# Expert passes of a routed feed-forward layer: units of two tiles in place of groups of four

**Trace summary.** One profiled execution on the slowest core, in us unless ns is written; L12 is line 12 of the kernel. 1 busy time (PEld: TensorE's weight loads), 2 busy tenths in 40 slices (PEclk: granted clock), 3 DMA queues, 4 the chain that ended last, 5 costly groups with the idle time before them and its releaser, 6 DMA issues. The chain is left out here.

```text
span 929.6 us, 16130 instructions
## 1 busy us (share of the span) xinstructions
PE 674.8 (73%) x4427; PEld 446.2 (48%) x4428; DVE 436.7 (47%) x998; ACT 358.1 (39%) x789; POOL 417.6 (45%) x433
## 2 busy tenths in 40 slices
PE   3789999999986988987731387767762687776760
PEld 2224434434442655665530276656652566665660
DVE  1155765665576289998884033323231232332330
ACT  0044435345443455433320154444441354444430
POOL 2000000000000007777777267777777277777774
PEclk9999999999997999999955599899896798899985
DMA  9996778966900662222221345555451433434320
GB/s 179 195 186 111 138 125 143 183 125 123 178 1 1 106 158 79 76 77 76 77 79 65 105 130 161 162 149 164 145 159 47 127 96 94 113 95 111 94 76 6
DMA packets 118036, 104.96 MB, mean 113 GB/s; under 512 B 27390, under 2 KB 111813, under 8 KB 118008
## 3 DMA queue, kind: packets, MB, share of 16 engines
q1 hardware_dynamic: 99400, 74.26, 39.4%
q0 software_dynamic: 17808, 30.19, 9.6%
q10 hardware_dynamic: 800, 0.16, 0.2%
HBM read 70.96 MB, written 35.61 MB: 115 GB/s over the span
## 5 line engine op out<-in xcount | busy, mean ns | idle before, releaser
L1259 POOL DMA_INDIRECT routed_rows<-cx x143 | 139.5, 976 | 62.1 <-issue 39.6
L1263 POOL DMA_INDIRECT out_dram<-cx x143 | 140.4, 982 | 59.0 <-issue 41.1
L711 POOL DMA_INDIRECT routed_rows<-rows x128 | 131.5, 1027 | 76.6 <-issue 74.5
L1378 DVE TENSOR_TENSOR chid<-cgl,ch 128x512 f32<-128x512 f32 (+1 forms) x74 | 49.8, 672 | 193.2 <-ACT cgl L1302 193.0
L1431 PE MATMUL ct<-cst,cx 128*128 128x128 f32 x288 | 50.6, 300 | 121.7 <-DMA cx<-routed_rows 121.4
L702 POOL MEMSET nW<- 128x256 f32 x1 | 0.3, 311 | 304.2 <-POOLq L243 304.2
L449 PE MATMUL tok<-xb,M 128*64 128x512 f32 x512 | 122.9, 615 | 11.9 <-DMA xb<-in_x_dram 11.9
L1450 PE MATMUL cyp<-w3s,chT 128*128 x576 | 93.7, 311 | 10.3 <-issue 6.1
L1302 ACT ACTIVATE cgl<-ch,cx 128x128 f32<-128x128 f32 x288 | 82.3, 368 | 46.5 <-PE ch L1439 46.0
L1431 PEld LDWEIGHTS ct<-cst,cx 128*128 128x128 f32 x288 | 32.8, 148 | 133.7 <-DMA cx<-routed_rows 133.6
L1450 PEld LDWEIGHTS cyp<-w3s,chT 128*128 128x128 f32 x576 | 79.4, 213 | 25.7 <-issue 25.4
(11 more groups left out here) (226 smaller groups left out, 1119.6 us busy)
## 6 DMA issues: line engine op xcount, KB each, us to landing
cx<-routed_rows SPq DMA_DIRECT2D x288, 99.0 KB, 2.0
xb<-in_x_dram SPq DMA_DIRECT2D x32, 576.0 KB, 9.5
xb<-in_x_dram SPq DMA_DIRECT2D x32, 512.0 KB, 9.4
routed_rows<-pad SPq DMA_DIRECT2D x2, 1683.0 KB, 17.5
routed_rows<-cx POOLq DMA_INDIRECT x143
out_dram<-cx POOLq DMA_INDIRECT x143
xb<-in_x_dram SPq DMA_DIRECT2D x32, 64.0 KB, 9.1
w<-in_L_ffn_w_dram SPq DMA_DIRECT2D x4, 512.0 KB, 9.9
```

The source lines that it names most:

```text
L711: pool.indirect_dma_start(out=xs[0], out_offset=bass.IndirectOffsetOnAxis(ap=rows[r][:, t, SLOT:SLOT + 1].bitcast(U32), axis=0), in_=rows[ ...
L1259: pool.indirect_dma_start(out=xs[1], out_offset=bass.IndirectOffsetOnAxis(ap=xt[j][:, t, NEXT:NEXT + 1].bitcast(U32), axis=0), in_=xt[j][: ...
L1263: pool.indirect_dma_start(out=out_rows, out_offset=bass.IndirectOffsetOnAxis(ap=xt[j][:, t, ID:ID + 1].bitcast(U32), axis=0), in_=xt[j][:, ...
L1378: return dve.tensor_tensor(hid[:, k, :].rearrange("p (t h) -> p t h", h=HID)[:, ts, :], gl[:, k, :].rearrange("p (t h) -> p t h", h=HID)[: ...
```

**Timings so far.**

| | before |
|---|---|
| median of 3 runs | 932.77 us (932.01 to 932.86) |
| the profiled execution's own time | 931.38 us |
| its span | 929.6 us |
| mean granted clock of TensorE | 0.896 |
| PE busy | 674.8 us (73%) |
| DVE busy | 436.7 us (47%) |
| ACT busy | 358.1 us (39%) |
| POOL busy | 417.6 us (45%) |
| scatter of the first pass, L1259, on POOL | 143 times, 976 ns each |
| scatter of the second pass, L1263, on POOL | 143 times, 982 ns each |

**Task.**

```python
h = tok_embedding(x, W)
h = h + attn(layernorm(h), Wk, Wq, Wv, Wlr, blr, Ws, bs)
# the feed-forward layer, of xn = layernorm(h):
probs = softmax(xn @ gate_w + gate_b)
top_probs, top_idx = top_k(probs, 2)
top_probs = top_probs / sum(top_probs)
# for each token and each of its two experts e, with weight p:
h = h + p * ((silu(xn @ w1[e]) * (xn @ w2[e])) @ w3[e])
```

**Modification.** Groups of four tiles become units of two (GT), with 12 row buffers of two tiles in place of 6 of four, so the rows held are the same. First-layer products go to three banks in place of two and are issued one unit further ahead of the gate. In TensorE's order a step is now: transpose back unit n, first-layer products of unit n+2, load the second-layer offsets of unit n and the first-layer offsets of unit n+3, transpose in unit n+3, second-layer products of unit n. The special opening of each pass, in halves, is gone; each pass opens with the same step from n = -3.

```diff
--- before.py
+++ after.py
@@ -38,11 +38,11 @@
 PAD_ROW = NE * REGION
 NTILES = NTOK // 128 + NE
 LIVE_TILES = (NTOK + NE * 127) // 128
-GT = 4
+GT = 2
 GROUPS = NTILES // GT
-DEPTH = 6
+DEPTH = 12
 FIRST = 3
-TURNS = (GROUPS - 2 - FIRST) // DEPTH
+TURNS = (GROUPS - 3 - FIRST) // DEPTH
...
-        HP = [ps(f"ch{c}", a, (128, GT, 2 * HID)) for c in range(2)]
+        HP = [ps(f"ch{c}", a, (128, GT, 2 * HID)) for c in range(3)]
         YP = [ps(f"cyp{c}", a, (128, GT, 128)) for c in range(2)]
         x_in = [sem(f"c_in{j}") for j in range(DEPTH)]
-        x_first = sem("c_first")
         y_out = [sem(f"c_out{j}") for j in range(DEPTH)]
         s = {n: sem("c_" + n) for n in "T1 xT H gl hid T2 hT Y wy y go".split()}
         PASS = 16 * GT * (GROUPS // DEPTH)
         UNSENT = [16 * (NTILES - LIVE_TILES) if j == DEPTH - 1 else 0 for j in range(DEPTH)]
-        COUNT = GROUPS + 1
-        HALF = GT // 2
-        HALVES = [slice(h * HALF, (h + 1) * HALF) for h in range(2)]
-
-        class Group:
+
+        class Unit:
...
-                step.begin(pick, Group(pick, 0, 0))
-                for n in range(1, FIRST):
-                    step(Group(pick, 0, n))
+                for n in range(-3, FIRST):
+                    step(Unit(pick, 0, n), n + 1 < FIRST)
                 with step.eng.Fori(0, TURNS, 1) as it:
                     for u in range(DEPTH):
-                        step(Group(pick, it, FIRST + u))
-                for n in range(FIRST + TURNS * DEPTH, GROUPS + 1):
-                    step(Group(pick, 0, n))
+                        step(Unit(pick, it, FIRST + u), u + 1 < DEPTH)
+                for n in range(FIRST + TURNS * DEPTH, GROUPS):
+                    step(Unit(pick, 0, n), n + 1 < GROUPS)
...
+                def send(at, tiles=GT):
                     j = at.j
-                    if at.pick == 0:
-                        pool.indirect_dma_start(
-                            out=xs[1], out_offset=bass.IndirectOffsetOnAxis(ap=xt[j][:, t, NEXT:NEXT + 1].bitcast(U32), axis=0),
...
+                    with pool.Fori(0, GROUPS // DEPTH - 1, 1) as it:
                         for j in range(DEPTH):
-                            at = Group(pick, it, j)
...
+                        send(Unit(pick, 0, n), min(GT, LIVE_TILES - n * GT))
...
-                def step(at):
+                def step(at, follows):
                     if at.exists():
                         at.done(act, "T2")
                         at.back(2).done(act, "Y")
                         act.copy(hT[:, at.j % 2, :], T2B[:, :]).then_inc(s["hT"], 1)
                     nxt = at.back(-1)
                     if nxt.exists():
+                        k = nxt.j % 2
                         nxt.done(act, "H")
                         nxt.back(2).done(act, "hid")
-                        silu(nxt, slice(0, GT)).then_inc(s["gl"], 1)
-                    nxt = at.back(-2)
+                        for t in range(GT):
+                            last = act.activation(gl[:, k, t * HID:(t + 1) * HID], HP[nxt.j % 3][:, t, 0:HID], ACT.Silu,
+                                                  scale=xt[nxt.j][:, t, ROOT:ROOT + 1])
+                        last.then_inc(s["gl"], 1)
+                    nxt = at.back(-3)
                     if nxt.exists():
                         nxt.done(act, "T1")
                         nxt.back(2).done(act, "H")
                         act.copy(xT[:, nxt.j % 2, :], T1B[:, :]).then_inc(s["xT"], 1)
 
-                step.begin = begin
...
+                def step(at, follows):
                     nxt = at.back(-1)
                     if nxt.exists():
+                        k = nxt.j % 2
                         nxt.done(dve, "gl")
                         nxt.back(2).done(dve, "T2")
+                        dve.tensor_tensor(hid[:, k, :].rearrange("p (t h) -> p t h", h=HID),
+                                          gl[:, k, :].rearrange("p (t h) -> p t h", h=HID), HP[nxt.j % 3][:, :, HID:], ALU.mult
+                                          ).then_inc(s["hid"], 1)
+                    if at.exists():
+                        k = at.j % 2
+                        at.done(dve, "Y")
+                        w = xt[at.j][:, :, WT + at.pick:WT + at.pick + 1].to_broadcast([128, GT, D])
+                        acc = xt[at.j][:, :, ACC:ACC + D]
+                        part = wy[:, k, :].rearrange("p (t f) -> p t f", f=D)
+                        dve.tensor_tensor(part, YP[k][:, :, 0:D], w, ALU.mult).then_inc(s["wy"], 1)
+                        at.done(dve, "wy")
+                        dve.tensor_tensor(acc, acc, part, ALU.add).then_inc(s["y"], 1)
+
...
-                def step(at):
-                    last = at.back(1)
-                    if last.exists() and not (isinstance(last.it, int) and last.n == 0):
-                        cols = weights(0, last)
-                        last.done(pe, "hT")
-                        last.back(2).done(pe, "y")
-                        down(last, cols, every)
+                def step(at, follows):
                     if at.exists():
                         at.done(pe, "hid")
-                        last.done(pe, "hT")
-                        turn_back(at, every)
-                    nxt = at.back(-1)
-                    if nxt.exists():
-                        cols = weights(2, nxt)
-                        nxt.done(pe, "xT")
-                        nxt.back(2).done(pe, "hid")
-                        up(nxt, cols, every)
+                        at.back(1).done(pe, "hT")
+                        for t in range(GT):
+                            mm = pe.transpose(T2B[:, t * 128:(t + 1) * 128], hid[:, at.j % 2, t * 128:(t + 1) * 128], ident)
+                        mm.then_inc(s["T2"], 1)
                     nxt = at.back(-2)
                     if nxt.exists():
-                        nxt.loaded(pe)
+                        k = nxt.j % 2
+                        cols = ready.pop(nxt.n) if nxt.n in ready else weights(2, nxt)
+                        nxt.done(pe, "xT")
+                        nxt.back(3).done(pe, "hid")
+                        for t in range(GT):
+                            lhs = xT[:, k, t * 128:(t + 1) * 128]
+                            pe.matmul(HP[nxt.j % 3][:, t, :], lhs, w12h_f[:, bass.ds(cols[t], 2 * HID)], start=True, stop=False)
+                            mm = pe.matmul(HP[nxt.j % 3][:, t, :], lhs, w12l_f[:, bass.ds(cols[t], 2 * HID)], start=False, stop=True)
+                        mm.then_inc(s["H"], 1)
+                    if at.exists():
+                        down_cols = weights(0, at)
+                    nxt = at.back(-3)
+                    if nxt.exists():
+                        if follows:
+                            ready[nxt.n] = weights(2, nxt)
+                        nxt.landed(pe, x_in)
                         nxt.back(1).done(pe, "xT")
-                        turn_in(nxt, every)
-
-                step.begin = begin
+                        for t in range(GT):
+                            mm = pe.transpose(T1B[:, t * 128:(t + 1) * 128], xt[nxt.j][:, t, 0:2 * D], ident)
+                        mm.then_inc(s["T1"], 1)
+                    if at.exists():
+                        k = at.j % 2
+                        at.done(pe, "hT")
+                        at.back(2).done(pe, "wy")
+                        for t in range(GT):
+                            mm = pe.matmul(YP[k][:, t, :], hT[:, k, t * 128:(t + 1) * 128], w3s[:, bass.ds(down_cols[t], 128)],
+                                           start=True, stop=True)
+                        mm.then_inc(s["Y"], 1)
+
+                ready = {}
```

More of the change, by code:

```diff
@@ L1192, in back @@
             def back(self, k):
-                return Group(self.pick, self.it, self.n - k)
+                return Unit(self.pick, self.it, self.n - k)
             def exists(self):
@@ L1198, in done, with landed @@
             def done(self, eng, name):
[L1199 to L1209, removed]
+                if not isinstance(self.it, int) or self.n >= 0 or self.pick:
+                    eng.wait_ge(s[name], self.g + (1 + self.pick * GROUPS))
+            def landed(self, eng, sems, fewer=0):
+                count = (self.turn + 1) * 16 * GT - fewer
                 if not isinstance(self.it, int):
@@ L1213, in landed @@
                     eng.wait_ge(sems[self.j], count)
-            def loaded(self, eng):
-                early = 16 * HALF * (self.pick + 1) if self.j == 0 else 0
-                self.landed(eng, x_in, (self.turn + 1) * 16 * GT - early)
         def steps(step):
             for pick in range(PICKS):
-                step.begin(pick, Group(pick, 0, 0))
-                for n in range(1, FIRST):
-                    step(Group(pick, 0, n))
+                for n in range(-3, FIRST):
+                    step(Unit(pick, 0, n), n + 1 < FIRST)
                 with step.eng.Fori(0, TURNS, 1) as it:
                     for u in range(DEPTH):
```

(153 more changed lines are left out.)

**Forecast.** The prediction took GpSimd's row scatters to bound both expert passes. With the steady state unchanged, each pass's opening would gain 4 us less 1.3, net 2.7, or 5.4 us for both, giving 927.4 us, range 924 to 935.

**Outcome.** Run time went up by 5.6%.

The changed kernel took 984.78 us (median, 983.9 to 986.59) against 932.82 us of the kernel before on the same chip: a ratio of 1.0562, 95% interval 1.0544 to 1.0580. It is 52 us slower, and the prediction had 5 us faster.

What follows compares the result with a forecast made beforehand.

Steps and rivals of the forecast that it cites:

- GpSimd sets the pace in both passes: Both expert passes: GpSimd's row scatters, 0.97 us busy and 0.30 us apart, bound the time; 143 take 182 us per pass.
- The opening of each pass gains 2.7 us: Start of each pass: two-tile units remove 4 us of scatter waits, first scatter 1.3 us later; 5.4 us for both.
- 1.3 was put: Start of each pass: the first scatter was expected 1.3 us later, behind work of the second unit.
- The steady state holds, a unit takes 2.0 us: Steady state: gate, activations, transpose, copy and handing over take 2.0 us per unit, under two scatters' 2.55; no time change.
- Strongest way to slower: waits and register loads don't halve, a unit takes 2.65 us, 942 us: TensorE's order becomes the bound; 144 units lose 0.1 us each, 14 us less 5 gained; chance of slower 0.19.

**Why the prediction was wrong.**

**What set the measured time.** Each unit of two tiles makes TensorE fetch weight offsets from a table into registers by two loads, back to back in its own queue. A load took 0.55 us where the old load of four values took 0.33, and TensorE stood idle for 1.14 us per unit. A unit came to (748.57 - 538.24) / 142 scatters x 2 = 2.96 us, where GpSimd's two scatters need 2.55, and to 2.91 in the second pass (206.67 / 142 x 2). With the loads taken out of the steps, and with them the choice of expert, the kernel took 927.74 us, 0.6% under the kernel before. With as many loads in the same places, but each reading four values from a multiple of four entries (0.33 us), it took 929.77 us. The loads are the cause, and their length is enough of it.

In time that adds up as follows. With these short loads the scatters of the two passes stretched over 182.3 and 181.4 us, in the changed kernel over 210.3 and 206.7: 53 us more. The kernel before had 186.2 and 186.7, 9 us more than with short loads, 8 of them in its openings. That leaves 44 of the 52 us; 6 more are first scatters that come 3.2 us later in each pass, and 2 lie ahead of the passes and at the end.

**"GpSimd sets the pace in both passes": right for the kernel before and wrong for the one after.** TensorE took the pace over. Without the loads (927.74 us), and with one load of four values from a multiple of four for two units (929.85 us), GpSimd's wait between scatters is back at 0.30 us.

**"The opening of each pass gains 2.7 us": right in mechanism, too large.** The waits for the third and fifth tile, 4.0 us in the second pass, do vanish: with short loads its first five scatters follow at 1.28 us each. But the first scatter came 2.8 us later than in the kernel before (14.50 us of idle time ahead of it, not 11.73), where 1.3 was put, without a working. In the changed kernel itself the first scatter of the first pass came at 538.24, 10.55 us after the first transpose at 527.69; before it was 7.55 (525.99 to 533.54). Work of the next two units now stands ahead of the first result, and a product takes 0.41 us there, in both kernels, in place of 0.28 later. With short loads the net is 1.3 us in the second pass and 1.8 in the first (4.3 us of waits gone, 17.08 us of idle time ahead of the first scatter in place of 14.53), 3 us in all, which is what the kernel gained (929.77 against 932.84).

**"The steady state holds, a unit takes 2.0 us": the step that failed.** The sum followed the data from gate to gate, over ScalarE, VectorE and one transpose, and left out TensorE's own order: what its queue has to do in one step, loads included, which it put at nothing. A unit took 2.96 us, not 2.0 and not the 2.55 of two scatters. In one step of the trace after, 1.40 us pass from the start of the transpose in to the start of the last product (701.90 to 703.30), and 1.74 more until the next transpose in (705.04), of which the two loads are 0.55 and 0.84. The loads were in the trace before, on TensorE's queue, with 0.33 us each; two per four tiles, each with four transposes ahead of it, and they showed as little idle time: with "issue" ahead of its products TensorE idled 7.1 us in the 350 us looked at (580 to 930). Doubled in number alone they would have made 0.67 us per unit and still have fitted, as the run with short loads shows.

**"Strongest way to slower: waits and register loads don't halve, a unit takes 2.65 us, 942 us": the right culprit, mis-sized.** The loads did not only fail to halve, they grew: a load of two took 1.6 times a load of four, and a unit lost 0.4 us and not 0.1. No row read before the change had a load of two, so its length could not be read there.

**The place "behind the products" hid nearly nothing.** The change put both loads behind the first-layer products of a step. In the steps looked at, the first load starts when the last product starts, not when the first is issued. With the loads put back to the two places of the kernel before, and still 0.55 us long, the kernel took 963.59 us, 21 us less than the change. So standing side by side costs 21 us at this length of load. It is no share to be added to another: with short loads, side by side as well, nothing of the loss was left.

The Trainium skill bears on this in two places. "Runtime: NRT & Kernel Launch", section "Instruction fetch mechanics", puts the load instruction at about 200 ns per register, over uncached AXI. Carried over to these loads from a table in SBUF, that gives estimates of 0.4 us for two values and 0.8 for four. The traces have 0.55 for two, 1.0 for four from an odd unit's start and 0.33 for four from a multiple of four, so no one figure per register holds here. "DMA: Bandwidth & Descriptors", section "Latency and other measured facts", states a floor of about 600 ns for a tensor_load; the 327 to 333 ns of the aligned loads lie well under it, and here the measurement decides.

**What to carry to other kernels.**

When a unit of work is made smaller, list what is paid once per unit in each engine's own queue, register loads included, and not only the matmuls and the waits: here two loads of 0.33 us per group became four loads of 0.55 us for the same tiles. An engine that idles with "issue" ahead of an instruction is to be looked up in the view of its queue, where loads and register operations have durations of their own. And a change that puts queue instructions "behind" matmuls is worth only what the queue runs ahead, which the start times of the last matmul and of the load show.

**What the hardware showed that was not expected.**

The time of a load from a table in SBUF into registers depends on where it starts more than on how many values it brings:

| values, start | TensorE, us | seen in |
|---|---|---|
| 4, multiple of four entries | 0.33 | the kernel before; both runs with aligned fours |
| 2, multiple of two, every other one a multiple of four | 0.55 | the kernel after; the run with the loads put apart |
| 4, two behind a multiple of four | 1.0 to 1.3 | one load for an odd unit and the next; fours from every unit's own start |

From 0.55 for two and 1.0 for four one can estimate some 0.23 us per value, with 0.09 besides, though two numbers fit any such line; that values which don't fill a stretch of four (16 bytes) from its start are fetched one by one is a reading of these three numbers and was not tested further. SyncE shows the same step, 0.30 us for aligned fours and 0.48 for twos. Reading four values to use two is then the faster way only from a multiple of four: the kernel took 984.78 us with loads of two, 929.77 us with fours from such starts, and 1018.21 us with fours from every unit's own start.
